# Attention block: mask, queries and values loaded ahead of the other weights, bias spread inside the loop; expert block: first tokens fetched ahead of three lists

### What is the reference?

```python
def _L0_conv_ref(hidden_states, pos, w_qkv, w_dw, b_dw, freqs, w_out, b_out):
    qkv = jnp.einsum('nchw,oc->nohw', hidden_states, w_qkv)                  # 512 -> 1536 channels, 64 x 64 pixels
    qkv = jax.lax.conv_general_dilated(qkv, w_dw, ...) + b_dw                # depthwise 3 x 3
    q, k, v = ...                                                            # 8 heads of 64
    q, k = _apply_rotary(q, theta), _apply_rotary(k, theta)
    out = _na2d(q, k, v, 7, scale)                                           # each pixel attends to a 7 x 7 window
    return jnp.einsum('nchw,oc->nohw', out, w_out) + b_out

def _L0_ffn_ref(x, router_w, bias, shared_w_gate, ...):
    router_probs = jax.nn.softmax(x @ router_w.T + bias)
    topk_p, topk_i = jax.lax.top_k(router_probs, 6)                          # 6 of 64 experts, gates normalised
    expert_in = ...                                                          # tokens gathered by expert, at most 768 each
    expert_out = (silu(expert_in @ w_gate) * (expert_in @ w_up)) @ w_down    # 512 -> 256 -> 512
    return shared_out + sparse                                               # two shared experts, and the gated sum

x = x + _L0_conv_ref(_ln_c(x), ...)
t = _to_tokens(x)
t = t + _L0_ffn_ref(_ln_t(t), ...)
x = _from_tokens(t, x)
```

### Which lines change?

In the attention block the mask gets a semaphore of its own and stays early in the list of loads. The values 1 to 3 and the second strip now come ahead of bias, output weights, router weights and router bias. Setting the query tiles to zero is split in two, the first half at the head of VectorE's work and the second in its loop. The matmul that spreads the bias moves into TensorE's loop at i = 0, with the wait for the four loads of w_in ahead of it, and the copy into VectorE's loop at i = 2. GpSimd widens the first tile before it waits for the bias and waits for the zeroed lists only ahead of its main loop. In the expert block the tokens of blocks 0 and 1 are fetched after five of the eight lists; the last three lists follow, and VectorE transposes lists 1 to 7 after the tokens of blocks 0 and 1.

```diff
--- before.py
+++ after.py
@@ -449,7 +449,7 @@
         strip_in, xt_in, x1_out, tn_out, ids_out = [
             [sem(f"{n}{s}") for s in range(2)] for n in ("strip_in", "xt_in", "x1_out", "tn_out", "ids_out")]
         v_in = [sem(f"v_in{s}") for s in range(4)]
-        w_in, setup, zeroed = sem("w_in"), sem("setup"), sem("zeroed")
+        mask_in, w_in, setup, zeroed, q_zeroed = sem("mask_in"), sem("w_in"), sem("setup"), sem("zeroed"), sem("q_zeroed")
         scored, masked, exp_done, turned, turn_copied, value_done, o_copied = [
             sem(n) for n in ("scored", "masked", "exp_done", "turned", "turn_copied", "value_done", "o_copied")]
         inv_done, spread, heads_done, projected, x1_done, var_done, rstd_done, tn_done, tnT_done, tnT_copied = [
@@ -499,15 +499,15 @@
 
                 load_strip(0)
                 load_values(0)
-                for d, src in ((mask[:, :, :], masks.rearrange("m p n -> p m n")), (wo[:, :, :], w_out), (bo[:, :], b_out),
-                               (rw[:, :, :], router_w), (rb[:, :], router_b)):
-                    sp.dma_start(d, src).then_inc(w_in, 16)
+                sp.dma_start(mask[:, :, :], masks.rearrange("m p n -> p m n")).then_inc(mask_in, 16)
                 for n in range(1, 4):
                     load_values(n)
                 load_strip(1)
+                for d, src in ((bo[:, :], b_out), (wo[:, :, :], w_out), (rw[:, :, :], router_w), (rb[:, :], router_b)):
+                    sp.dma_start(d, src).then_inc(w_in, 16)
                 load_x(0)
                 load_x(1)
-                sp.wait_ge(setup, 9)
+                sp.wait_ge(setup, 5)
                 sp.dma_start(ids_d.rearrange("(p n) a -> p (n a)", p=P), zeros[:, :]).then_inc(zeroed, 16)
                 for T in range(NT + 5):
                     if 0 <= T - 5 < NT:
@@ -612,13 +612,15 @@
                             last = nc.tensor.matmul(ps_x[:, :], aoT[r // 4 % 2][:, c, 2 * (r % 4):2 * (r % 4) + 2, :], wo[:, c, :], start=c == 0, stop=c == CC - 1)
                         last.then_inc(projected, 1)
 
-                pe.wait_ge(w_in, 80)
-                pe.wait_ge(setup, 9)
-                nc.tensor.matmul(ps_x[:, :], ones[0:1, :], bo[:, :], start=True, stop=True).then_inc(bias_spread, 1)
-                pe.wait_ge(bias_copied, 1)
                 for i in range(-2, LAST):
                     if 0 <= i + 2 < UNITS:
                         score_heads(i + 2)
+                    if i == 0:
+                        pe.wait_ge(w_in, 64)
+                        pe.wait_ge(setup, 5)
+                        nc.tensor.matmul(ps_x[:, :], ones[0:1, :], bo[:, :], start=True, stop=True).then_inc(bias_spread, 1)
+                    if i == 4:
+                        pe.wait_ge(bias_copied, 1)
                     if 0 <= i < UNITS:
                         turn_heads(i)
                     tail(i)
@@ -687,7 +689,7 @@
                         nc.scalar.activation(expo[:, :], logit[:, :], ACT.Exp, bias=nbig[:, :], accum_out=esum[:, :])
                         nc.scalar.activation(top_e[:, :], big8[:, 0:TOPK], ACT.Exp, bias=nbig[:, :], accum_out=gsum[:, :]).then_inc(routed_exp, 1)
 
-                act.wait_ge(setup, 9)
+                act.wait_ge(q_zeroed, 2)
                 for h in range(CC):
                     tile_queries(0, h)
                 for i in range(-2, LAST):
@@ -696,6 +698,7 @@
                     tail(i)
                     s, u = divmod(i - 4, 16)
                     if 0 <= s and s + 1 < STRIPS and u % 3 == 0 and u < 12:
+                        act.wait_ge(q_zeroed, 4)
                         tile_queries(s + 1, u // 3)
                     if 0 <= i + 2 < UNITS:
                         exp_heads(i + 2)
@@ -793,21 +796,26 @@
                         wait(dve, ranked, r)
                         nc.vector.tensor_reduce(taken[:, :], chosen[:, :, :].rearrange("p k e -> p e k"), AX.X, ALU.add).then_inc(taken_done, 1)
 
+                def clear_queries(s):
+                    for a in range(2):
+                        nc.vector.memset(q_tile[s][a * HD:(a + 1) * HD, :, :, (1 - a) * HD:(2 - a) * HD], 0.0).then_inc(q_zeroed, 1)
+
+                clear_queries(0)
                 nc.vector.memset(ones[:, :], 1.0).then_inc(setup, 1)
-                nc.vector.memset(zeros[:, :], 0).then_inc(setup, 1)
                 nc.vector.memset(power[:, :], -0.5).then_inc(setup, 1)
                 nc.vector.memset(counts[:, :], 0.0).then_inc(setup, 1)
                 nc.vector.tensor_copy(token_f[:, :], k_sb[:, K_P:K_P + 1]).then_inc(setup, 1)
-                for s in range(2):
-                    for a in range(2):
-                        nc.vector.memset(q_tile[s][a * HD:(a + 1) * HD, :, :, (1 - a) * HD:(2 - a) * HD], 0.0).then_inc(setup, 1)
-                dve.wait_ge(setup, 9)
-                dve.wait_ge(w_in, 80)
-                dve.wait_ge(bias_spread, 1)
-                nc.vector.tensor_copy(bo_all[:, :], ps_x[:, :]).then_inc(bias_copied, 1)
+                nc.vector.memset(zeros[:, :], 0).then_inc(setup, 1)
+                dve.wait_ge(setup, 5)
+                dve.wait_ge(mask_in, 16)
                 for i in range(-2, LAST):
                     if 0 <= i + 2 < UNITS:
                         mask_heads(i + 2)
+                    if i == -1:
+                        clear_queries(1)
+                    if i == 2:
+                        dve.wait_ge(bias_spread, 1)
+                        nc.vector.tensor_copy(bo_all[:, :], ps_x[:, :]).then_inc(bias_copied, 1)
                     tail(i)
 
 
@@ -868,12 +876,13 @@
                         nc.gpsimd.tensor_tensor(inv_wide[T % 2][:, :, :, half * SIDE:(half + 1) * SIDE], place,
                                                 inv[T % 2][:, half * CC:(half + 1) * CC].unsqueeze(2).unsqueeze(3).to_broadcast([P, CC, SIDE, SIDE]), ALU.mult).then_inc(widened, 1)
 
-                pool.wait_ge(setup, 9)
-                pool.wait_ge(zeroed, 16)
+                pool.wait_ge(setup, 5)
+                widen(0)
                 pool.wait_ge(bias_copied, 1)
                 add_bias(0)
-                for T in range(TILES_A_STRIP + 1):
+                for T in range(1, TILES_A_STRIP + 1):
                     widen(T)
+                pool.wait_ge(zeroed, 16)
                 for r in range(NT + 3):
                     if r < NT:
                         power_half(r)
@@ -1019,11 +1028,18 @@
                                                      in_offset=bass.IndirectOffsetOnAxis(quarter[s][:, f:f + 1], 0)).then_inc(x_in[s], 16)
 
                 last_turn = last_used(pool)
-                for q in range(NB // Q):
+                def list_group(q):
                     nc.gpsimd.indirect_dma_start(out=ids[:, q, :], out_offset=None, in_=ids_d.rearrange("(n p) a -> n (p a)", p=P),
                                                  in_offset=bass.IndirectOffsetOnAxis(blocks.lists[:, q:q + 1], 0)).then_inc(ids_in[min(q, 1)], 16)
-                for s in range(R):
-                    fetch(0, s)
+
+                for q in range(NB // Q - 3):
+                    list_group(q)
+                fetch(0, 0)
+                fetch(0, 1)
+                for q in range(NB // Q - 3, NB // Q):
+                    list_group(q)
+                fetch(0, 2)
+                fetch(0, 3)
                 with pool.Fori(1, TURNS - 1) as j:
                     with pool.If(j < last_turn):
                         for s in range(R):
@@ -1165,9 +1181,9 @@
                     list_rows(0, 0, 1)
                     for i in range(4):
                         quarters(0, i)
-                    list_rows(1, 1, NB // Q)
                     turn_x(0, 0)
                     turn_x(0, 1)
+                    list_rows(1, 1, NB // Q)
                     gated(0, 0)
                     quarters(1, 0)
```

### Where does the old version spend its time?

One profiled execution on the slowest core, in us unless ns is written; L12 is line 12 of the kernel. 1 busy time (PEld: TensorE's weight loads), 2 busy tenths in 40 slices (PEclk: granted clock), 3 DMA queues, 4 the chain that ended last, 5 costly groups with the idle time before them and its releaser, 6 DMA issues. The chain is left out here.

```text
span 2834.6 us, 33986 instructions
## 1 busy us (share of the span) xinstructions
PE 2422.5 (85%) x7915; PEld 1274.7 (45%) x7916; DVE 1536.7 (54%) x2730; ACT 816.6 (29%) x1966; POOL 1349.2 (48%) x1428
## 2 busy tenths in 40 slices
PE   5668839244999999838999999999999999799999
PEld 3334314113777777523444444444444444344444
DVE  5988999984477777743222222222222222256675
ACT  2323313113755665301222222222222222211110
POOL 3000000000155555567666777667767666376554
PEclk8889969676999999959999999999999999999999
DMA  4044232046455543217875544565456655277665
GB/s 147 19 88 86 50 78 56 0 92 198 138 133 164 156 145 102 66 68 239 288 269 166 166 142 164 186 230 185 142 167 209 204 182 167 81 237 242 206 205 164
DMA packets 189040, 427.04 MB, mean 151 GB/s; under 512 B 38931, under 2 KB 68883, under 8 KB 179220
## 3 DMA queue, kind: packets, MB, share of 16 engines
q1 hardware_dynamic: 108436, 261.65, 30.5%
q0 software_dynamic: 49408, 107.66, 13.0%
q10 hardware_dynamic: 31104, 56.64, 5.3%
HBM read 301.39 MB, written 124.42 MB: 150 GB/s over the span
## 5 line engine op out<-in xcount | busy, mean ns | idle before, releaser
L1018 POOL DMA_INDIRECT xg<-tn_d,quarter x864 | 817.5, 946 | 352.4 <-issue 252.7
L1051 PE MATMUL ps_u<-w,xT 128*128 x1728 | 784.9, 597 | 28.8 <-DVE xT L1157 28.4
L1162 DVE TENSOR_TENSOR h<-sg,ps_u 128x256 f32<-128x256 f32 x216 | 91.0, 421 | 808.3 <-ACT sg L1105 808.3
L1051 PEld LDWEIGHTS ps_u<-w,xT 128*128 128x128 f32 x1728 | 312.9, 191 | 346.8 <-issue 346.2
L343 DVE SCALAR_TENSOR_TENSOR acc<-raw,tp,acc 128x4096 f32<-128x4096 f32 x96 | 430.3, 4485 | 48.9 <-ACT acc L274 45.5
L232 PE MATMUL ps_q<-xn,wt 128*128 128x512 f32 x768 | 351.3, 620 | 118.9 <-DMA wt<-in_w_qkv 112.7
L1069 PE MATMUL ps_y<-w,hT 128*128 x864 | 406.1, 592 | 1.5 <-ACT hT L1100 1.5
L849 POOL TENSOR_TENSOR xt<-xt,bo_all 128x512 f32<-128x512 f32 x32 | 41.3, 1290 | 613.9 <-DMA ids_d<-zeros 613.6
L232 PEld LDWEIGHTS ps_q<-xn,wt 128*128 128x128 f32 x768 | 153.2, 202 | 310.1 <-issue 188.4
L1253 POOL DMA_INDIRECT got<-rows_d,place x192 | 209.9, 1093 | 152.1 <-DVE o L1352 59.7
L1157 DVE STREAM_TRANSPOSE xT<-xg 128x512 f32<-128x512 f32 x216 | 238.9, 1106 | 44.9 <-DMA xg<-tn_d,quarter 27.1
(11 more groups left out here) (182 smaller groups left out, 2672.0 us busy)
## 6 DMA issues: line engine op xcount, KB each, us to landing
w<-in_experts SPq DMA_DIRECT2D x64, 1536.0 KB
rows_d<-y ACTq DMA_DIRECT2D x216, 256.0 KB
v<-v_win SPq DMA_DIRECT2D x64, 392.0 KB
v_win<-tmp SPq DMA_DIRECT2D x256, 56.0 KB
k<-k_d SPq DMA_DIRECT2D x8, 1792.0 KB, 12.3
xg<-tn_d,quarter POOLq DMA_INDIRECT x864
rows_d<-zero SPq DMA_DIRECT2D x10, 1024.0 KB, 12.1
xr<-in_x_tok SPq DMA_DIRECT2D x32, 256.0 KB, 2.8
```

Source lines behind the costliest of these rows:

```text
L1018: nc.gpsimd.indirect_dma_start(out=xg[s][:, f, :], out_offset=None, in_=tn_d.rearrange("n (q c) -> (n q) c", q=QS), in_offset=bass.Indirec ...
L1051: last = nc.tensor.matmul(ps_u[s % 2][:, :], xT[s % 2][:, c * P:(c + 1) * P], w[:, bass.ds(slot, 1), c * 2 * F:(c + 1) * 2 * F].rearrange( ...
```

### What were the times without the change?

| what | value |
|---|---|
| time, median of three runs | 2836.19 us (2832.58 to 2836.63) |
| time of the profiled execution | 2836.41 us |
| its span | 2834.6 us |
| TensorE busy | 2422.5 us (85%) |
| VectorE busy | 1536.7 us (54%) |
| GpSimd busy | 1349.2 us (48%) |
| granted clock, 620 to 680 us | 0.50 |
| granted clock, 680 to 700 us | 0.80 |
| granted clock, 760 to 1300 us | 0.92 |

### Did it help?

Change in run time: +0.44%.

The kernel became slower. Its median is 2851.17 us over 13 runs (2842.74 to 2857.58), beside 2836.63 us over 13 runs of the kernel before (2831.68 to 2848.62). The ratio is 1.0044 with a 95% interval of 1.0032 to 1.0057; of 2836.6 us that is +12.5 us (9.1 to 16.2); the two medians lie 14.5 us apart. The profiled execution took 2854.5 us and has a span of 2852.6 us, 18.0 us more than before.

What follows compares the result with a forecast made beforehand. The prediction took the loads to bound the start of the attention block, with a chain through TensorE behind it. From 2836.2 us, +8.5 for attention and -1 for the experts gave 2843.7, rounded to 2843.5 us, range 2836 to 2850.

Steps and rivals of the forecast that it cites:

- Scoring starts early: Start of the attention block: scoring begins before the router bias, near 672, masking near 675; the gain ends at i = 0.
- The time of the wait from bytes: Attention loop, i = 0: 9.46 MB instead of 5.37 MB must arrive, in near 690, with the release near 692.
- The delay stays: Attention loop: first transposes near 694, about 7.5 us later; the chain through TensorE keeps the delay, +8.5 us.
- the 1 us for slow units: Attention loop after the wait: TensorE restarts at the low clock, and a few slow units add about 1 us.
- the step that failed: Expert block: gated product of block 0, after the seven lists, ends near 1290 against 1290.50; counted as -1 us.
- the landing of the lists: Expert block: last three lists issued behind eight fetches; the gated product after all seven ends near 1290, against 1290.50.
- The first tokens: Start of the expert block: the first tokens land about 3.5 us sooner than 1282.77.
- what a late product costs: Expert block, after block 0's gated product: no cost for a late product was counted; the block's total was -1 us.
- The sum: Whole kernel: 2836.2 + 8.5 - 1 = 2843.7 us, rounded to 2843.5; chance of slower by over 0.2% 0.63.

### Why was the prediction right in its direction and short in the expert block?

**The main cause is the order of the loads.** The change lets TensorE score and VectorE mask before the output weights are there, but the attention loop waits for them at i = 0, just ahead of its first transposes: not because it uses them there, but because they share one semaphore with the bias. The change issues these four loads (bias, output weights, router weights, router bias) behind values 1 to 3 and the whole second strip. With the change TensorE idled 13.19 us there and began its first transposes 8.7 us later than before. With only the attention half of the change the kernel was 11.1 us slower (7.1 to 15.0). With the same half and only the four weight loads put back ahead of those values and that strip, the wait was 0.68 us, the first transposes came 5.4 us sooner than before, and the time was 13.9 us below that of the attention half alone, level with before (ratio 0.9990, 0.9975 to 1.0004).

**Scoring starts early, but only three units of it fit.** Forecast: scoring near 672, masking near 675, the gain ends at i = 0. Measured: 671.35 and 677.07 us, and after three units the wait. The path was right; masking began 2 us later than forecast.

**The time of the wait from bytes.** Forecast: 9.46 MB stand ahead of the release instead of 5.37 MB, they are in near 690, and the release follows 2 us later, at 692. Measured: the bytes in near 691, the release at 693.01. The last load, 0.2 KB, took 15.0 us from issue to release, as it stood behind megabytes. The page "DMA: Bandwidth & Descriptors" of the Trainium skill, section "Queues, rings and completion order", says that each DMA engine takes descriptors in the order of their ring and that the increment of a semaphore lands only after every earlier write of that engine. By that, a small load issued last waits for the earlier writes of the engines that carry it, and the trace agrees.

**The delay stays.** Forecast: the first transposes near 694, 7.5 us late, and about 1 us for the low clock, 8.5 us in all. Measured: 695.01, that is 8.7 us, and 8.4 us at the fourth to eighth tile. The delay did stay, but the close match of 8.5 and 8.4 us is in part luck: the release came 1 us later than forecast, and the 1 us for slow units did not add to it. In this profiled execution the attention block lost 6 us more, at stretches where the granted clock fell to 0.50. A kernel whose attention block was not touched at all lost 12.1 us in that block in its own profiled execution, against the one of before, 4.6 us of it between the same two tiles. With only the attention half, the profile shows such a step at another place: 21.23 us instead of 16.01 from one tile to the next near 1130 us, with the clock at 0.50 from 1140 to 1144. So single profiles can't book such steps on the change; the 13 runs of each kernel can, and their ratio gives 12.5 us for the whole.

**The expert block: the step that failed.** Forecast: the first gated product runs near 1290 on the time axis of the trace before, as soon as the lists end, and the block gains 1 us. Measured from the block's start, which is the issue of the expert weights, the product began 2.2 us later than before, and by the sixth product the block was 3.9 us late. With only the expert half of the change it was 1.8 us at the first product and 2.6 us at the sixth, and the kernel's time was +2.6 us (-1.1 to 6.5). Two terms were wrong. First, the landing of the lists: before, they were transposed 2.9 us after the end of their last issue (1272.76 to 1275.67), and behind eight token fetches it took 6.1 us (1298.31 to 1304.40). The last issue itself was 1 us later than eight more fetches would make it, as GpSimd waited 1.29 us for the token numbers of the first fetch. The first tokens erred the other way: forecast 3.5 us sooner, measured 6.15 us (transposed 15.13 us after the block's start instead of 21.28), and it didn't help, as the product waited for the lists. Second, what a late product costs: TensorE idled 9.50 us in one piece, fell to the low clock (0.50 from 1306 to 1310 us), and ran the eight matmuls of block 1 in 6.33 us instead of 3.63. That second term was put at nothing.

The product's input was ready at 1298.7 and VectorE idled 5.92 us, but the lists stood ahead in its program. The page "Perfetto Trace Analysis" of the Trainium skill, section "Tensor Engine Instruction (MATMUL, LD_WEIGHTS)", says that VectorE and ScalarE are strictly first in, first out. The trace agrees: the product started at 1307.29, right after the lists. With only the expert half of the change, and in it the product placed ahead of the lists, it started 23.19 us after the block's start instead of 31.24, but the gap came back one block later, 6.43 us long, in front of the tokens of block 2, which came no sooner than before (34.34 us after the block's start, 34.55 before). That kernel was 5.1 us slower than before (1.4 to 9.1).

**The sum.** +8.5 - 1 was forecast, giving 2843.5 us, with a chance of 0.63 for slower by over 0.2%. Measured +12.5 us by the ratio; 8.4 us from the start of attention and 2.6 to 3.9 us from the start of the experts make 11.0 to 12.3 us. So the forecast was 5 us short, and 3.6 to 4.9 us of that lie in the expert block, whose sign it had wrong. The median of 2851.17 us is 1.2 us above the upper end of the forecast range; applied to the 2836.19 us that the range was built on, the ratio gives 2848.7 us, which is inside it.

What stays open: why the kernel with the product ahead of the lists has a ratio of 1.0018 when its trace is only 1.1 us late at the sixth product. Its runs spread from 2836.04 to 2851.17 us, and its profiled one was among the long ones (2850.83 us), with an attention block 12.1 us longer than in the profile before. Four of its twelve runs took 2848.35 us or more, where one of 43 runs of the kernel before did, and the other eight lie between 2836.04 and 2841.17. Whether its order makes the long runs more frequent or four were chance is not shown. What makes the granted clock fall in one execution and not in another, with the same idle time ahead of it, is not shown either. It was not tried whether the eight lists issued first, with VectorE's new order kept, would be free of loss.

### What carries over to other kernels?

Loading "what is needed first" first has to go by the first wait, not by the first use: the output weights are used at step 19 of the loop, but their semaphore was waited for at step 0, together with a 2 KB bias that was spread there. Keep such a group of loads ahead of anything that isn't waited for sooner; with this order the wait was 0.68 us instead of 13.19. A semaphore of its own for the small load, which would leave the large ones late, is another way, and was not tried here. And where an engine walks its program in order, a transfer that comes later also holds up the ready work that stands behind its consumer, and a first block that comes sooner gains nothing if the third comes when it did.

### What did the runs show of the hardware that was not expected?

An unchanged attention block of some 600 us differed by 12.1 us between two profiled executions (601.32 and 613.45 us). 9.1 us of that are two steps at the low granted clock, the first from 803 to 811 us at 0.50 where the profile before had 1.00. TensorE's idle time just ahead of it was the same in both, 1.71 and 1.73 us. The difference is as large as the whole effect measured here, 12.5 us, and only many runs of each kernel separate the two.

The time from issue to landing of indirect transfers changed with what stood ahead of them. The first tokens were transposed 1.6 us after the end of their last fetch's issue with five lists ahead (1289.55 to 1291.18), and 5.0 us with eight lists ahead (1277.76 to 1282.77). Whether the lists do this, or the expert weights that are on their way meanwhile, was not separated.
